# Eight product chunks instead of six, the head's copy on VectorE, and scores nine steps ahead

### What is the reference?

```python
# layer 0
h = relu(layernorm(x))
x = x + (A / rowsum(A)) @ h @ W_in + (A.T / rowsum(A.T)) @ h @ W_out
# layer 1, n = 3327 nodes, d = 128 heads, inner size h = 8
h = relu(layernorm(x))
q = (h @ Wq.T).reshape(d, n, 8); k = ...; v = ...
a = einsum('dnh,dmh->dnm', q, k) * scale
a = softmax(a + adj + adj, axis=2)
out = einsum('dnm,dmh->dnh', a, v).reshape(n, 8 * d)
x = x + out @ Wo.T
```

### Which lines change?

Eight chunks of a head go by product and 18 in nine pairs (before: six, and 20 in ten pairs). There are eight single buffers instead of four and six pair buffers instead of eight. TensorE makes scores nine steps ahead of the values instead of eight. VectorE copies the finished head, after step 12 of the next one; ScalarE's loop holds exponentials alone and is no longer shifted by five units. The counts of the semaphores `kept` and `stored` start one higher to match.

```diff
--- before.py
+++ after.py
@@ -46,11 +46,11 @@
 COLT = 4
 QW = NB // COLT
 assert QW * COLT == NB
-DOUBLES = 8
-SINGLES = 4
+DOUBLES = 6
+SINGLES = 8
 GROUP = 4
 CHUNKS_AT_ONCE = 5
-PRODUCTS = 6
+PRODUCTS = 8
 LIMIT = 30.0
 
 
@@ -912,8 +912,8 @@
         LOADS = 16 * (PARTS + PARTS * PARTS + 1 + 3)
         STORES = 16 * COLT
         CLEARED = 8
-        SCORE_LEAD = 8
-        KEEP_LAG = 5
+        SCORE_LEAD = 9
+        KEEP_AFTER = 12
         assert GROUP * products % SINGLES == 0 and GROUP % 2 == 0
 
         first_of_group = {steps[0]: g for g, steps in enumerate(plan.groups)}
@@ -956,7 +956,7 @@
 
             with runs(sp):
                 for k in range(2):
-                    sp.sem_inc(stored[k], STORES)
+                    sp.sem_inc(stored[k], 2 * STORES)
                 sp.wait_ge(prefetched, 16 * len(Steps(PRODUCTS).prefetched))
                 if products:
                     for g in plan.prefetched:
@@ -981,7 +981,7 @@
                                 load_adjacency(b + 1, range(len(plan.groups)))
                         store(b, HEADS - 2 + k, k)
                 for k in range(2):
-                    sp.wait_ge(stored[k], STORES * (BLOCKS * HEADS // 2 + 1))
+                    sp.wait_ge(stored[k], STORES * (BLOCKS * HEADS // 2 + 2))
 
         @block.gpsimd
         def _(pool):
@@ -1063,6 +1063,14 @@
                 dve.wait_ge(k_zero, 2)
                 for k in range(2):
                     dve.memset(k_all[k][SHIFT_ROW:SHIFT_ROW + PARTS, 0:N], 1.0).then_inc(cleared, 1)
+
+                def keep_head(i, b, head):
+                    k = head % 2
+                    dve.wait_ge(used, STEPS * i + (b * BODIES * STEPS + (head + 1) * C + AHEAD))
+                    dve.wait_ge(stored[k], STORES * (GROUP // 2) * i + STORES * (b * BODIES * (GROUP // 2) + head // 2 + 2))
+                    dve.tensor_copy(o[k][:], acc[k][:, 0:QW]).then_inc(kept, 1)
+
+                dve.sem_inc(kept, 1)
                 for b in range(BLOCKS):
                     with dve.Fori(0, BODIES) as i:
                         for n in range(STEPS):
@@ -1073,6 +1081,9 @@
                                 dve.wait_ge(used, plan.used_by(i, plan.last_like(plan.slot, n)) + (b * BODIES * STEPS + AHEAD))
                                 dve.scalar_tensor_tensor(out=slot(n), in0=at[:, plan.chunk[n], :], scalar=2.0,
                                                          in1=score[plan.buffer(n)][:, 0:NB], op0=ALU.mult, op1=ALU.add).then_inc(added, 1)
+                            if n % C == KEEP_AFTER:
+                                keep_head(i, b, n // C - 1)
+                keep_head(0, BLOCKS, -1)
 
         @block.scalar
         def _(act):
@@ -1090,26 +1101,10 @@
                     act.wait_ge(added, plan.of_kind_before(i, steps[-1] + 1, False))
                     act.activation(doubles[buffer][:], doubles[buffer][:], ACT.Exp).then_inc(exped, 1)
 
-            def keep_head(i, head):
-                act.wait_ge(used, STEPS * i + ((head + 1) * C + AHEAD))
-                act.wait_ge(stored[head % 2], STORES * (GROUP // 2) * i + STORES * (head // 2 + 1))
-                act.activation(o[head % 2][:], acc[head % 2][:, 0:QW], ACT.Copy).then_inc(kept, 1)
-
-            def body(i, more):
-
-                for m in range(KEEP_LAG, UNITS + KEEP_LAG):
-                    if m < UNITS or more:
+            with runs(act):
+                with act.Fori(0, BLOCKS * BODIES) as i:
+                    for m in range(UNITS):
                         exponential(i, m)
-                    if m % (UNITS // GROUP) == KEEP_LAG - 1:
-                        keep_head(i, m // (UNITS // GROUP) - 1)
-
-            with runs(act):
-                act.sem_inc(kept, 2)
-                for m in range(KEEP_LAG):
-                    exponential(0, m)
-                with act.Fori(0, BLOCKS * BODIES - 1) as i:
-                    body(i, True)
-                body(BLOCKS * BODIES - 1, False)
 
 
 def project_out(nc, o_d, out, keep):
```

### What does the profiler show before the change?

How to read it: one execution, slowest core, us unless ns; L and a number is a source line. 1 busy time by engine, 2 the same in 40 slices (tenths; PEclk the granted TensorE clock), 3 DMA queues, 4 the chain that set the end, 5 groups by cost and what they waited for, 6 DMA issues and landing times. The chain is left out here.

```text
span 11445.2 us, 545249 instructions
## 1 busy us (share of the span) xinstructions
PE 10747.6 (94%) x216535; PEld 6833.4 (60%) x216535; DVE 10355.4 (90%) x10893; ACT 10428.5 (91%) x9224; POOL 6440.7 (56%) x3236
## 2 busy tenths in 40 slices
PE   8759999999999999999999999999999999999998
PEld 6526666666665666666666666666666666666666
DVE  7679999999998999999998999999999999999997
ACT  3359999999999999999999999999999999999996
POOL 4345555555555555555555555555555555555554
PEclk9889999999999999999999999999999999999999
DMA  6571111111112111111112111111112111111112
GB/s 223 176 249 40 40 40 40 40 40 40 39 41 76 40 40 40 40 40 40 40 40 77 40 40 40 39 40 39 40 40 79 40 40 40 40 40 40 39 40 80
DMA packets 572920, 651.18 MB, mean 57 GB/s; under 512 B 172173, under 2 KB 511251, under 8 KB 566867
## 3 DMA queue, kind: packets, MB, share of 16 engines
q1 hardware_dynamic: 570130, 617.66, 19.4%
q0 software_dynamic: 832, 1.71, 0.0%
HBM read 485.17 MB, written 133.77 MB: 54 GB/s over the span
## 5 line engine op out<-in xcount | busy, mean ns | idle before, releaser
L1074 DVE SCALAR_TENSOR_TENSOR at_double<-attention_adj_t,at_score 128x832 f32<-128x832 f32 x10240 | 9685.7, 1016 | 832.5 <-PE at_score L1019 827.0
L999 POOL TENSOR_TENSOR at_single<-at_single,attention_adj_t 128x832 f32<-128x832 f32 x3072 | 6104.4, 1987 | 4422.1 <-ACT at_single L1088 4390.9
L1091 ACT ACTIVATE at_double<-at_double 128x1664 f32<-128x1664 f32 x5120 | 8097.9, 1632 | 63.7 <-DVE at_double L1074 55.4
L1019 PE MATMUL at_score<-at_q,at_k 128*32 128x512 bf16 (+1 forms) x106496 | 7397.2, 349 | 233.8 <-ACT at_double L1091 171.2
L1035 PE MATMUL at_acc<-at_double,at_v 128*9 128x208 f32 x81920 | 5546.9, 339 | 221.6 <-issue 220.8
L1019 PEld LDWEIGHTS at_score<-at_q,at_k 128*32 128x32 bf16 x106496 | 3668.4, 145 | 2662.5 <-DVE at_double L1074 1152.0
L1088 ACT ACTIVATE at_single<-at_score 128x832 f32<-128x832 f32 x3072 | 2757.6, 898 | 394.2 <-PE at_score L1019 394.2
L1035 PEld LDWEIGHTS at_acc<-at_double,at_v 128*9 128x9 f32 x81920 | 2165.7, 91 | 1244.2 <-issue 278.4
L1035 PE MATMUL at_acc<-at_single,at_v 128*9 128x208 f32 x24576 | 1650.9, 339 | 0.0
L1035 PEld LDWEIGHTS at_acc<-at_single,at_v 128*9 128x9 f32 x24576 | 655.7, 91 | 282.0 <-issue 0.7
L287 POOL TENSOR_TENSOR layer_col_acc<-layer_col_acc,st_a_rows 128x3328 f32<-128x3328 f32 x26 | 189.2, 7278 | 181.0 <-DMA st_a_rows<-in_adj_dram 181.0
(11 more groups left out here) (123 smaller groups left out, 1251.8 us busy)
## 6 DMA issues: line engine op xcount, KB each, us to landing
at_k<-k_parts_scratch SPq DMA_DIRECT2D x1536, 156.0 KB
at_q<-q_parts_scratch SPq DMA_DIRECT2D x4608, 13.0 KB
at_v<-v_scratch SPq DMA_DIRECT2D x512, 112.5 KB
adj_t_scratch<-st_a_t SPq DMA_DIRECT2D x26, 1664.0 KB, 7.6
st_a_rows<-in_adj_dram SPq DMA_DIRECT2D x25, 1663.5 KB, 8.7
attention_adj_t<-adj_t_scratch SPq DMA_DIRECT2D x16, 2080.0 KB, 16.6
attended_scratch<-at_o SPq DMA_DIRECT2D x1920, 7.3 KB
q_parts_scratch<-pr_partsq SPq DMA_DIRECT2D x39, 512.0 KB, 4.6
```

The costliest lines, as they stand in the source:

```text
L999: pool.tensor_tensor(slot(n), slot(n), at[:, plan.chunk[n], :], ALU.mult).then_inc(multiplied, 1)
L1019: last = pe.matmul(score[plan.buffer(n)][32 * t:32 * (t + 1), a:b], keys[:, 32 * t:32 * (t + 1)], q[k][:, a:b], start=True, stop=True, til ...
L1074: dve.scalar_tensor_tensor(out=slot(n), in0=at[:, plan.chunk[n], :], scalar=2.0, in1=score[plan.buffer(n)][:, 0:NB], op0=ALU.mult, op1=ALU ...
L1091: act.activation(doubles[buffer][:], doubles[buffer][:], ACT.Exp).then_inc(exped, 1)
```

### What were the times without the change?

| what | value |
|---|---|
| median of 3 runs | 11439.6 us (11436.19 to 11452.0) |
| profiled execution, its own time | 11446.91 us |
| span of the profile | 11445.2 us |
| TensorE (PE) busy | 10747.6 us (94%) |
| VectorE (DVE) busy | 10355.4 us (90%) |
| ScalarE (ACT) busy | 10428.5 us (91%) |
| GpSimd (POOL) busy | 6440.7 us (56%) |
| pairs' exponentials, L1091 | 5120, 8097.9 us |
| products' exponentials, L1088 | 3072, 2757.6 us |
| heads' copies, L1096 | 512, 181.4 us |

### Did it help?

Slower: a run takes 1.4% more time than it did.

The changed kernel takes 11610.38 us in the median (11594.17 to 11614.91, 4 runs) against 11439.35 us before: a ratio of 1.0144, with a 95% interval of 1.0129 to 1.016. It is 171 us slower. The profiled execution took 11594.17 us, with a span of 11592.5 us and a mean granted TensorE clock of 0.978, where the kernel before had 0.99.

A forecast was written before the change was run, and what follows sets the result against it. ScalarE was taken to bound the attention loop, at 19.3 us of exponentials a head. 11440 - 115 (copy) - 40 (longer lead) + 10 (stream stage) = 11295 us; predicted 11300 us, range 11190 to 11450.

The forecast's parts named there:

- A head would get 0.2 us shorter: Inside the attention loop, ScalarE's path per head loses the 0.2 us copy, from 19.5 us; over 512 heads about 115 us.
- trades pairs for singles at no cost: ScalarE's exponentials in a head: eight products and nine pairs take 19.3 us, as six and ten did; moved chunks cost nearly zero.
- VectorE took the copy: VectorE in a head: drops from 18.8 to 16.9 us plus a copy estimated at 0.4 us, with room to catch up.
- GpSimd stayed under its limit: GpSimd's products in a head: rise to 15.9 us, still under ScalarE's 19.3 us.
- the six pair buffers were enough: Pair buffers in the attention loop: one of six returns after 17 steps, more than the nine of lead.
- the 115 us forecast for the copy: Head copy leaving ScalarE's path: 0.2 us a head over 512 heads, about 115 us saved.
- The longer lead would hide 0.3 us of the gap at the loop edge: Between bodies of four heads: nine steps of lead hide perhaps 0.3 us, 128 times, about 40 us saved.
- The gap was taken as a fixed amount of TensorE's time: Gap in each body of four heads, where ScalarE waited 3.56 us for scores; the longer lead hides perhaps 0.3 us.
- The stream stage would give back 10 us: The stream stage writes two more chunks of exponentials, perhaps 10 us added back.
- The rival named in the prediction: In a head, ScalarE holds score banks, TensorE waits: 19.9 us a head, about 11640 us; chance of slower overall 0.14.

### Why was the prediction wrong?

The forecast was 11300 us, within 11190 to 11450, and faster with a chance of 0.78. The kernel took 11610 us, 1.4% slower. The main cause is one number of the change, the lead of the scores: with it alone put back from nine to eight the kernel took 11413.86 us, 196 us less and faster than before. With ScalarE's table load out of the loop as well, the same step from nine to eight was worth 255 us, 11508.67 against 11253.8 us. A lead of nine puts the instructions of one step more ahead of TensorE's loop; TensorE then stalls for instructions after 22 matmuls of each body instead of 30, and for longer, and its clock falls to half behind most loop edges. The second cause is the table load.

- **A head would get 0.2 us shorter, as ScalarE loses its copy and trades pairs for singles at no cost** (a pair is the exponential of two chunks, a single that of one chunk that goes by product). This held. From one pair run to the next ScalarE took 19.29 us after the change and 19.5 us before, with no gap inside a head. VectorE took the copy (0.37 us) with ease, GpSimd stayed under its limit, and the six pair buffers were enough: VectorE waited for TensorE to release one for 0.7 us in 2000. With the lead at eight and the table kept, the kernel took 11253.8 us, 186 us less than before: more than the 115 us forecast for the copy, as ScalarE's idle time fell too, from 83.9 to 75.7 us in 2000. The gain was there, and it was paid away at the loop edge.
- **The longer lead would hide 0.3 us of the gap at the loop edge, 40 us in all.** This step failed, in sign and by six times in size. A step of lead was taken for a step of stock from which ScalarE could live while TensorE pauses. In an edge of the kernel with nine and the table kept, the step scored more ahead of the edge is a single, and ScalarE was through with it and the pair behind it 1.0 us after the body's first matmul; the next one that it can take in its fixed order came behind both of TensorE's pauses, and ScalarE stood still for 4.32 us. What the ninth step did change is where the second pause falls and how long both last: medians over 126 edges of 1.33 and 2.02 us with nine, 0.99 and 1.60 us with eight. Over 2000 us ScalarE's idle time was 123.1 us with nine and 75.7 us with eight.
- **The gap was taken as a fixed amount of TensorE's time.** It is not: it hangs on how many instructions stand ahead of the loop. With the lead at eight, 8 matmuls and 8 weight loads more ahead of the loop, run once, cost 147 us (11401.18 against 11253.8 us), and the second pause moved to the place that it has with nine. The other part is the pattern: with nine and a single as the first score behind the edge the kernel came down from 11508.67 to 11441.33 us, although it had a new wait of 0.77 us a body. How the 255 us divide between place and pattern is not settled, since both act on the same gap. What TensorE waits for in the second pause is instructions: in all eight traces it went on 1.2 to 1.7 us after a transfer of 16 KB of instructions had landed. That transfer starts about 0.5 to 0.8 us after the body's first matmul (medians) with either lead, so with 22 matmuls at hand instead of 30 TensorE runs dry earlier and waits longer.
- **TensorE's clock was left out of the forecast.** In the kernel before the clock fell behind only 3 of 126 loop edges, in the kernel after behind 74. After the change TensorE idled most of 4 us behind an edge and then ran at 0.50 for 4 us, at 1.2 GHz, doing 52 matmuls where it otherwise does 96, so that ScalarE had to wait once more (1.63 us). The mean clock was 0.978, and it was 0.99 again with the lead at eight and the table kept. With the table kept, the clock fell behind 111 of 126 edges with nine and behind 7 with eight. No run holds the clock fixed, but bodies of one trace with equal pauses can be compared: with nine, of those whose two pauses add to 3.0 to 3.3 us, the 7 with full clock took 80.97 us in the median and the 22 behind whose edge the clock fell took 82.36. For sums of 2.5 to 3.0 and 3.3 to 3.6 us the difference is 1.25 and 1.9 us. At 104 edges more this is 130 to 200 us, an estimate: half of the 255 us or more goes through the clock, if such bodies differ in nothing else.
- **The table load was not seen.** The old loop stood behind five exponentials, so that its table was set on entry; in the new one the loop is the first to need the table, and the load sits in it, 128 times 1.28 us. Taking it out was worth 102 us with the lead at nine and 160 us at eight. Put into the kernel before, it cost 71 us. It costs less than 1.28 us where ScalarE would have waited for scores anyway. The Trainium skill, page "ScalarE: Activation LUTs", section "What ACT_TABLE_LOAD costs", gives 1283 ns for the load and about 1380 ns of drain with it for a switch to a different set; this trace has the 1283 ns, but where the set stays the same, as here, the load cost 1.6 us from one instruction's possible start to the next's, and the measurement decides.
- **The stream stage would give back 10 us.** It was less: ScalarE's first exponential of the attention started at 821.6 us, against 819.4 us before, and the table load of 1.28 us, which now stands behind the wait for the first scores, is part of that.
- **The rival named in the prediction** was a head lengthened to 19.9 us by TensorE waiting on the score buffers, for 11640 us. Its time was near and its mechanism wrong, as the head became shorter.

### What carries over to other kernels?

When a loop is the first code to use a ScalarE function, count the table loads per iteration; one small activation of the same table ahead of the loop takes them out. Before a pipeline is made deeper, look in the trace at what the limiting engine could take next while the feeding engine pauses, and at what the deeper pipeline puts ahead of the loop: here the ninth step cost 255 us, and the same number of instructions ahead of the loop, without the deeper lead, cost 147. Where a large unrolled loop on TensorE pauses at its back edge, the number of instructions ahead of the loop is a setting like any other; vary it before judging another change by a per cent, and read the granted clock in short stretches behind the edge, since the page's tenths show it as 9 throughout.

### What did the runs show of the hardware?

- TensorE's second pause behind the back edge of a loop of 104 steps depends on the place of the loop in its instruction stream. 16 instructions more ahead of the loop moved it by 8 matmuls at all 126 edges and cost 147 us in 128 bodies, 1.15 us each. The page of the kernel after has the instruction transfers in its part 3: `q8 instruction: 1926, 31.56 MB, 1.1%`. That is 16.4 KB each, and 15 start in a body. TensorE went on from the second pause 1.2 to 1.7 us after one of them had landed, in all eight traces; the first matmul of a body comes 1.6 to 1.84 us behind another in five of them, and up to 2.45 us in the rest. The Trainium skill, page "Runtime: NRT & Kernel Launch", section "Instruction fetch mechanics", says that instructions come in blocks of 16 KiB, 256 instructions, and that a taken branch to a block not at hand has to fetch it first. The trace agrees: the transfers have that size, the pauses stand at the branch and right behind it and end shortly after a transfer has landed, and the second moves against the code when the code is shifted.
- The clock fell to half behind an edge after pauses of 1.58 and 2.02 us, or of 0.53 and 2.26 us, and stayed at 1.00 behind 0.35 and 1.31 us. The length of the pauses does not decide alone. With the second pause 30 matmuls into the body, the clock stayed at 1.00 behind pauses of 1.62 and 1.92 us (lead of eight, table kept, edge at 3075.84); with it 22 matmuls in, the clock fell behind 1.22 and 1.52 us (lead of nine, table kept, edge at 2889.7). By kernel, the clock fell behind 3, 7, 14 and 18 of 126 edges in the four with the second pause 30 matmuls in, and behind 49, 74, 82 and 111 in the four with it at 22.
- A table load of 1283 ns in each of 127 or 128 bodies cost 71, 102 or 160 us, that is 0.56, 0.8 or 1.25 us each, by how long ScalarE would have waited at that place without it.
